# Distances copied straight into the slot table, weight transfers on another queue, and products of two batches in turns

### What does this kernel compute?

```python
x: (32, 64, 256)   ctx: (32, 256, 256)          # batch, rows, features
def _pairwise_euclidean(a, b):                   # per batch: a = 64 normalised rows, b = 256 rows
    aa = jnp.sum(a * a, axis=-1)[:, None]
    bb = jnp.sum(b * b, axis=-1)[None, :]
    return jnp.sqrt(jnp.maximum(aa + bb - 2.0 * (a @ b.T), 0.0))
def _align_one(small, large):
    D = _pairwise_euclidean(small, large)
    R = _dtw_cost(D)        # r[i,j] = d[i,j] + min(up, left, diag), row by row
    i_idx, j_idx, valid = _backtrack(R, T_small, T_large)
    ...                     # rows of small are added up along the path
# then mamba2(...) with W_in, conv, W_out and a mixture of 8 experts with W1, W2, Ws1, Ws2
```

### What does the change do?

SP copies each tile's distances from `ds` into `Dk` itself, in eight copies (four blocks, two batches), each into one partition; the HBM tensor is no longer used, and the scan waits for all copies. SP's loops are unrolled. Loads and stores of the weight pieces go from ScalarE's queue to SP's, behind the 16 other weight loads and between the look-up writes. The token statistics are taken for one quarter of the tokens, the rest at tiles 1 to 3. The products of the two batches alternate matmul by matmul.

```diff
@@ SP @@
-                    def store(n, par):
-
-                        wait(sp, a_root, n + 1)
-                        sp.dma_start(dist_rows[bass.ds(n * P, P), :], ds[:, par, :]).then_inc(dist_out[par], 16)
...
-                    for q in range(4):
+                    def store(n):
+
+                        sp.wait_ge(a_root, n + 1)
                         for g in range(BLOCKS):
-                            first = CHUNK * g + quarter * q
-                            sp.dma_start(Dk[32 * QUAD[g]:32 * QUAD[g] + 32, first:first + quarter, :],
-                                         dist[:, quarter * q:quarter * q + quarter, BI * g:BI * g + BI]
-                                         ).then_inc(dist_in[q], 16)
+                            for b in range(PAIR):
+                                row = 32 * QUAD[g] + n * PAIR + b
+                                sp.dma_start(Dk[row:row + 1, CHUNK * g:CHUNK * g + T, :],
+                                             ds[T * b:T * b + T, n % 2, BI * g:BI * g + BI]).then_inc(dist_out[n % 2], 16)
+
+
+                    tokens(0)
+                    load(0)
+                    load(1)
+                    tokens(1)
+                    load(2)
+                    tokens(2)
+                    load(3)
+                    tokens(3)
+                    for n in range(NT):
+                        if n + CR < NT:
+                            load(n + CR)
+                        store(n)
                     assert weights() == N_W
...
+                    def load_piece(i):
+                        dst, sem_ = piece_views(i)[0], raw_in[i % RAW]
+                        src = W_in.rearrange("(c p) n -> p c n", p=P)
+                        if i >= RAW:
+                            sp.wait_ge(w_diff, i - RAW + 1)
...
+                    def store_piece(i):
+                        _, upper, lower = piece_views(i)
+                        sp.wait_ge(w_lower, i + 1)
...
+                    def pieces():
+                        for i in range(PIECES):
+                            store_piece(i)
+                            if i + RAW < PIECES:
+                                load_piece(i + RAW)
+                            yield
+
+                    sp.wait_ge(a_mm, NT)
+                    for i in range(RAW):
+                        load_piece(i)
+                    work = pieces()
+                    for c in range(0, CHUNKS - 1, 2):
+                        for _ in range(3):
+                            next(work, None)
+                        look_ups(c, 2)
                     look_ups(CHUNKS - 1, 1)
@@ VectorE @@
+                    def statistics(q):
+                        tiles = range(NT // 4 * q, NT // 4 * q + NT // 4)
+                        v.wait_ge(s_x[q], 16)
+                        for t in tiles:
+                            ins = v.bn_stats(bn_a[:, t, :], X[:, t, :])
+                        ch.link(ins)
...
-                        if s % (T // 4) == 0 and s < T:
-                            v.wait_ge(dist_in[s // (T // 4)], 16 * BLOCKS)
+                        if s == 0:
+                            for par in range(2):
+                                v.wait_ge(dist_out[par], 8 * NT * BLOCKS * PAIR)
@@ ScalarE: load_piece and the stores of lower_half are taken out @@
-                    act.wait_ge(a_mm, NT)
-                    for i in range(RAW):
-                        load_piece(i)
                     work = halves()
@@ TensorE @@
-                            q = slice(T * b, T * b + T)
-                            for c in range(KC):
+                        for c in range(KC):
+                            for b in range(PAIR):
+                                q = slice(T * b, T * b + T)
                                 pe.matmul(bank[4 + par][q, 0:S], lhsT=xt[:, par, c, q], rhs=ct_t[:, par, b, c, :],
                                           start=(c == 0), stop=False)
-                            for h in range(2):
+                        for h in range(2):
+                            for b in range(PAIR):
+                                q = slice(T * b, T * b + T)
                                 mm = pe.matmul(bank[4 + par][q, P * h:P * h + P],
```

More of the change, by code:

```diff
@@ L302, in stores_before @@
             def stores_before(n, par):
-                return (n - par) * 8
+                return (n - par) * 8 * BLOCKS * PAIR
             with nc.Block() as block:
@@ L363, in tokens, with load @@
                         sp.dma_start(X[:, t, :], x_rows[:, t, :]).then_inc(s_x[q], 16)
[L365 to L370, removed]
+                    def load(n):
+                        if n >= CR:
+                            sp.wait_ge(a_c_t, (n - CR + 1) * 2)
+                            sp.wait_ge(a_mm, n - CR + 1)
+                        sp.dma_start(cr[:, n % CR], ctx_tiles[:, n * PAIR:n * PAIR + PAIR]).then_inc(ctx_in[n % CR], 16)
                     def weights():
@@ L394, in weights @@
                         return n
-                    def store(n, par):
-                        wait(sp, a_root, n + 1)
-                        sp.dma_start(dist_rows[bass.ds(n * P, P), :], ds[:, par, :]).then_inc(dist_out[par], 16)
-                    for q in range(4):
[L403 to L418, removed]
-                        for g in range(BLOCKS):
-                            first = CHUNK * g + quarter * q
-                            sp.dma_start(Dk[32 * QUAD[g]:32 * QUAD[g] + 32, first:first + quarter, :],
-                                         dist[:, quarter * q:quarter * q + quarter, BI * g:BI * g + BI]
-                                         ).then_inc(dist_in[q], 16)
+                    def store(n):
+                        sp.wait_ge(a_root, n + 1)
+                        for g in range(BLOCKS):
+                            for b in range(PAIR):
[14 more added lines that the diff above has]
+                        store(n)
                     assert weights() == N_W
@@ L432, in look_ups @@
                                          steps_.rearrange("b (u w) -> b u w", u=n)[:, :, 0:CHUNK * BI]).then_inc(s_table, 16)
-                    with sp.Fori(0, CHUNKS // 2) as c:
-                        look_ups(c * 2, 2)
-                    assert CHUNKS % 2 == 1
+                    def load_piece(i):
[3 more added lines that the diff above has]
+                            sp.wait_ge(w_diff, i - RAW + 1)
+                        if i < IN_PIECES:
+                            c, o = piece_columns(i)
+                            sp.dma_start(dst, src[:, c, o:o + PIECE]).then_inc(sem_, 16)
+                        elif i == IN_PIECES:
+                            sp.dma_start(dst.rearrange("p (c n) -> p c n", c=KC), src[:, :, 2 * INNER:PROJ]).then_inc(sem_, 16)
+                        else:
+                            e = i - IN_PIECES - 1
+                            up, down = (W1[e], W2[e]) if e < E else (Ws1, Ws2)
+                            sp.dma_start(dst[:, 0:D].rearrange("p (c h) -> p c h", c=KC),
+                                         up.rearrange("(c p) h -> p c h", p=P)).then_inc(sem_, 16)
+                            sp.dma_start(dst[:, D:2 * D], down).then_inc(sem_, 16)
@@ new lines, in store_piece @@
+                    def store_piece(i):
+                        _, upper, lower = piece_views(i)
+                        sp.wait_ge(w_lower, i + 1)
+                        if i < IN_PIECES:
+                            c, o = piece_columns(i)
+                            which, first = o // INNER, o % INNER // P
+                            sp.dma_start(w_low[first:first + PIECE // P, :, which, c, :].rearrange("u p n -> p u n"),
+                                         lower.rearrange("p (u n) -> p u n", n=P)).then_inc(low_out[i % 4], 16)
+                        elif i > IN_PIECES:
+                            e = i - IN_PIECES - 1
+                            sp.dma_start(e_upper[:, e].rearrange("p a d -> p (a d)"),
+                                         upper.bitcast(F32)).then_inc(up_out[i % 2], 16)
+                            sp.dma_start(e_lower[e].rearrange("p a d -> p (a d)"), lower).then_inc(low_out[i % 4], 16)
@@ L437, in _ @@
                     look_ups(CHUNKS - 1, 1)
+                    for k in range(2):
+                        sp.wait_ge(up_out[k], 16 * sum(up_stores(i) for i in range(k, PIECES, 2)))
+                    for k in range(4):
+                        sp.wait_ge(low_out[k], 16 * sum(low_stores(i) for i in range(k, PIECES, 4)))
                     sp.wait_ge(s_w, 16 * N_W)
@@ L445, in _, with scales @@
                     ch = Chain(v, dve_done)
[L446 to L456, removed]
+                    def statistics(q):
[4 more added lines that the diff above has]
+                        ch.link(ins)
+                        for t in tiles:
+                            ins = v.bn_aggr(mv_a[:, t, :], bn_a[:, t, :])
+                        ins.then_inc(a_norm, 1)
```

(20 more changed lines are left out.)

### What did one profiled run look like?

The page is one execution under the profiler, slowest core; times in us unless marked ns, Lnnn a source line. Parts: engine busy times, 40 slices in busy tenths (PEclk is TensorE's granted clock), DMA queues, the critical chain, the costliest instruction groups (busy, mean ns, idle before and its releaser), DMA issues.

```text
span 944.1 us, 16948 instructions
## 1 busy us (share of the span) xinstructions
PE 793.8 (84%) x5686; PEld 608.0 (64%) x5686; DVE 685.1 (73%) x1546; ACT 387.2 (41%) x768; POOL 440.0 (47%) x369
## 2 busy tenths in 40 slices
PE   4994545606899999988999898799989987999897
PEld 3772212104678887776888677578877776888676
DVE  5564858796688887579888476898875579888534
ACT  3662545400344442444444234344441344444323
POOL 4000000000169994245899512579981245899513
PEclk9997978757989999798999889999998899999979
DMA  5549656404411110042111101411120112112002
GB/s 180 194 150 202 180 156 194 157 23 148 165 35 45 46 49 31 29 129 68 45 36 46 48 12 44 145 46 37 44 69 2 34 34 67 37 44 68 1 23 67
DMA packets 79461, 73.94 MB, mean 78 GB/s; under 512 B 23177, under 2 KB 62098, under 8 KB 79250
## 3 DMA queue, kind: packets, MB, share of 16 engines
q1 hardware_dynamic: 62018, 57.21, 20.5%
q10 hardware_dynamic: 17360, 15.63, 5.1%
HBM read 58.48 MB, written 13.11 MB: 76 GB/s over the span
## 4 chain that ended last, share of the span: by engine, by line
PE 52%; issue 10%; DVE 9%; POOL 2%; ACT 1%; DMA 1%; DVEq 0%; SPq 0%; POOLq 0%; ACTq 0%
PE bank L990 13%; PE bank L938 7%; PE bank L939 7%; PE bank L940 7%; PE bank L1044 4%; PE bank L1016 3%; PE bank L1029 2%; DVE d_acc L1415 2%; PE bank L963 1%; PE bank L1122 1%; PE bank L212 1%; PE bank L1127 1%; DVE X L1521 1%; POOL d_hh_low L1303 1%; PE bank L1124 1%
## 5 line engine op out<-in xcount | busy, mean ns | idle before, releaser
L1415 DVE SCALAR_TENSOR_TENSOR d_acc<-bank,cw,d_acc 128x504 f32<-128x504 f32 (+2 forms) x192 | 140.9, 734 | 57.0 <-ACT d_acc L1184 52.3
L1256 POOL TENSOR_TENSOR d_steps<-d_da_s,tri 128x1024 fp32r<-128x1024 f32 x64 | 126.3, 1976 | 29.4 <-DVE d_da_s L1387 29.4
L1303 POOL TENSOR_TENSOR d_hh_low<-d_th,d_hh_up 128x256 fp32r<-128x256 f32 x72 | 51.6, 740 | 183.2 <-ACT d_th L1239 183.2
L990 PE MATMUL bank<-w_out,d_yg 128*128 128x256 f32 x512 | 132.2, 404 | 2.3 <-POOL d_yg L1276 2.3
L938 PE MATMUL bank<-d_XT,w_in 128*128 128x512 f32 x264 | 118.0, 447 | 11.0 <-DVE d_acc L1415 11.0
L1267 POOL TENSOR_TENSOR d_M<-d_decay,d_G 128x512 f32<-128x512 f32 x64 | 97.5, 1524 | 35.5 <-DVE d_G L1460 14.7
L990 PEld LDWEIGHTS bank<-w_out,d_yg 128*128 128x128 f32 x512 | 95.9, 197 | 20.6 <-POOL d_yg L1276 3.5
L939 PE MATMUL bank<-d_XT_low,w_in 128*128 128x512 f32 x264 | 106.9, 405 | 0.0
L940 PE MATMUL bank<-d_XT,d_w_tile 128*128 128x512 f32 x256 | 102.9, 402 | 0.0
L1184 ACT ACTIVATE d_acc<-bank,cb,cw 128x512 f32<-128x512 f32 x64 | 49.8, 778 | 126.1 <-PE bank L940 126.1
L1249 POOL MEMSET d_gate<- 128x4 f32 x1 | 0.1, 110 | 212.3 <-POOLq L306 212.3
(11 more groups left out here) (215 smaller groups left out, 1792.6 us busy)
## 6 DMA issues: line engine op xcount, KB each, us to landing
cr<-in_ctx_dram SPq DMA_DIRECT2D x32, 512.0 KB, 5.1
d_w_tile<-w_low SPq DMA_DIRECT2D x64, 256.0 KB, 2.7
d_e_tile<-e_lower SPq DMA_DIRECT2D x36, 256.0 KB, 2.7
cr<-in_L_attn_W_in_dram ACTq DMA_DIRECT2D x16, 256.0 KB, 4.3
w_low<-a_ct ACTq DMA_DIRECT2D x16, 256.0 KB, 5.0
e_upper<-cr ACTq DMA_DIRECT2D x9, 256.0 KB, 2.2
e_lower<-a_ct ACTq DMA_DIRECT2D x9, 256.0 KB, 2.6
w_e<-e_upper SPq DMA_DIRECT2D x1, 2304.0 KB, 12.2
```

The costliest lines, as they stand in the source:

```text
L990: mm = pe.matmul((p_o0, p_o1)[t // 2][:, D * (t % 2):D * (t % 2) + D], lhsT=yg[:, c % 2, P * t:P * t + P], rhs=w_out[:, c, :], start=(c == ...
L1256: pool.tensor_tensor(steps[:, c % 2], da_s[:, :, 2 * c:2 * c + 2].rearrange("p q (h o) -> p q h o", o=1).broadcast_to([P, 2 * GT, 2, T]), ...
L1415: ins = v.scalar_tensor_tensor(a, p_x[:, :].rearrange(AL, t=T)[:, :, 0:T - back], cw[:, c, k:k + 1], a, ALU.mult, ALU.add)
```

### What were the times without the change?

| what | value |
|---|---|
| median of three runs | 948.41 us (945.35 to 950.35) |
| profiled execution, its own time | 945.95 us |
| its span | 944.1 us |
| TensorE, VectorE, ScalarE, GpSimd busy | 84%, 73%, 41%, 47% |
| stretch with the alignment and the weight pieces | about 0 to 216 us |

### What happened to the run time?

Change in run time: +5.2%.

The changed kernel takes 994.76 us (991.7 to 999.51) against 946.88 us before (medians of four runs each): 1.052 times as long, 95% interval 1.048 to 1.055. All of the loss lies ahead of the grouped work.

The account below looks back on a forecast made before the run. The prediction took order on SP's queue, weight pieces behind 16 weight loads, as the strongest cost, with grouped work unchanged. Terms -3 + 32 - 13 - 7 + 4 = +13 us gave 961 us, range 936 to 980 us.

Parts of the forecast that it names:

- the cost of the copies: Distance stage: SP's eight copies and one load per tile take about 3.7 us, no less than TensorE's, so it ends nearly unchanged.
- The term of -3 us: Scan start: 3 us earlier, because the round trip through the distances tensor before the scan's first step is removed.
- the alternating products of the two batches: Distance stage: they should shorten TensorE's part, about 3.6 us a tile; no size given for the shortening.
- the pieces behind the weight loads: SP's order: ScalarE's conversion and the scan's edge copies wait behind 16 weight loads, about 35 us; +32 us.
- The other possibility: Weight list drains in about 15 us, SP keeps up, scan starts 10 us earlier: about 930 us; over 0.5% faster: 0.24.
- The late look-ups: Look-ups behind the last pieces in SP's order come late and cost about +4 us.
- ScalarE's blocked issues: ScalarE's queue: its own issues no longer block (9.63 us for one alone), about -13 us.
- part of the choice scan's wait for ScalarE: Choice scan: part of the 17.9 us it waits for ScalarE is given back, -7 us.

### Why was the prediction right in its direction and wrong in its size?

The forecast was 961 us, from a sum of +13 us over the time before; measured were 994.76 against 946.88 us.

**The main cause, named and mis-sized.** The kernel became slower because two kinds of transfers were put on SP's queue: the copies of the distances straight into the slot table, and the loads and stores of the weight pieces. Each costs more than the rest of the change gains. With both put back the kernel took 926.85 us. With only the direct copies left in it took 967.10 us, 40.3 more; with only the pieces left on SP, 960.63 us, 33.8 more. Both together cost 67.9 us (994.76 - 926.85), less than the two alone, because an earlier scan start only lengthens the wait for the pieces (41.0 us with the copies gone, 33.6 with them). The 20 us gain of the rest brings the 67.9 down to the 48 measured.

**Wrong: the cost of the copies.** The step that failed was that eight copies and one load per tile take SP about 3.7 us, hardly more than TensorE's 3.6, so that the stage ends as before and the scan starts 3 us earlier. The term took the duration of issues that stand alone (0.36 to 0.38 us) for copies that follow each other. One copy from 64 partitions into one partition held the queue for 0.62 us from start to start (4.99 us for eight), a load 0.57, and a tile took 5.66 us. The term of -3 us measured +23.2 us (first scan step at 106.50 instead of 83.34 us). The 16 loads of the slot table in the kernel before gave 0.605 us each and were the nearer row:

```profile
78.17 9.68 SPq L421 DMA_DIRECT2D Dk<-distances  x16
```

That SP's time set the tile was shown by giving half of the copies to GpSimd's queue: SP's stayed at 0.6 us each, SP waited between tiles, and the time fell to 974.29 us. The landing of the copies, for which ScalarE waits before it reuses a buffer, is the next limit and a close one: a tile then still took 4.5 us.

**Also too small: what the copies hid.** The forecast let the alternating products of the two batches shorten TensorE's part without a number. With the distances back in HBM a tile took 2.69 us instead of 3.6, and with both transfers back the scan started at 64.88 us, 18.5 us earlier than before: the earlier first tile, 7.1 us (15.09 to 8.00), and the shorter tiles, for the rest. The Trainium skill, "TensorEngine Tiling (Array Packing)", section "When to Use Tiling", gives column tiling by two for a stationary operand 64 wide. The trace agrees in kind: products into the two halves of a bank ran side by side, 1.52 us a tile instead of 2.43. In the changed kernel none of it could show, because TensorE was busy for only 12.74 of 20 us in the distance stage.

**Right: the pieces behind the weight loads.** The step was that the 16 weight loads ahead of the pieces on SP would take about 35 us and stop the scan for +32. They took 33.7 us (104.75 to 138.45), ScalarE waited 34.83 us for its first piece and the scan 33.63 us for ScalarE; all its waits for ScalarE's edge copies grew from 3.8 to 37.9 us. The other possibility, that without ScalarE's traffic the loads drain in about 15 us, did not come. Spread behind the pieces on the same queue, the same loads gave 977.62 us, 17.1 less, so the order is the larger part of this cost; with the pieces on ScalarE's queue it was another 10.5 less. The late look-ups, put at +4 us, cost 4.9.

**Wrong: what is given back.** ScalarE's blocked issues (-13 us) and part of the choice scan's wait for ScalarE (-7) were counted as two gains. They were one wait seen twice: in the kernel before, 12.2 of the choice scan's 17.9 us lay in a single wait, just after ScalarE's queue had stood at 9.63 and 3.85 us of issues.

```profile
122.47 3.85 ACTq L661 DMA_DIRECT2D w_low<-a_ct  x1
126.93 0.70 DVE L529 TENSOR_TENSOR_SCAN Nk<-mk,Wk 128x260 f16<-128x260 f16 x1 [12.18 <-ACT Wk L690]
```

The wait fell to 5.5 us, a gain of 12.4, not 20; with the pieces back on ScalarE's queue it was 19.0 again. With the measured terms the sum reads +23.2 + 34.1 - 12.4 + 4.9 = +49.8 us, of which the grouped work gives back 1.6; the spans differ by 47.8.

**Left open.** Why a copy of 16 KB between two places in SBUF holds the queue for 0.6 us. In the changed kernel it is not the moving of the bytes, for nothing moved in more than half of the time while only these copies ran. Half as many copies with twice the rows gave 989.90 us, but there single issues were held for up to 2.9 us and the bytes moved without a break, so the run does not tell whether the 0.6 us is a fixed time of each issue. Open too is why a copy landed so much later, after 5.9 us, once two queues issued.

### What carries over to other kernels?

Price a series of DMA issues by a series in the trace, start to start, not by an isolated issue, and compare it with the tile it must fit in: here 9 issues at 0.62 and 0.57 us against a tile of 3.6 us. Before moving a transfer to another queue, read what stands ahead of it there in program order, and which engine's order the consumer stands in. And look whether two gains in a sum are one wait seen from two sides.

### What did the hardware show that was not expected?

Behind weight loads of a few KB, scattered in pieces of a few bytes, a queue stood for long with almost no data moving: in the changed kernel from 120 to 140 us the DMA moved 2 GB/s at a share of 0.11 (4159 packets, 0.05 MB), while one issue took 16.93 us. The block is not that instruction's own: with the loads spread out it took 0.49 us, and the transfers behind two earlier loads took 9.91 and 8.58 us. It needs no second queue in use, since it was 16.80 us with ScalarE issuing beside SP and 16.93 without. But it goes along with a block of the other queue: in the kernel before, ScalarE's issues of 9.63 and 3.85 us stood in the same stretch as SP's 16.80 us, and with the pieces back on ScalarE 7.80 and 5.72 us stood beside SP's 7.80 and 13.98. So the time that ScalarE lost before the change may itself come from SP's weight loads; no run leaves these loads out. The Trainium skill, "DMA: Bandwidth & Descriptors", section "Rules for kernel authors", says that a last dimension that is not contiguous is lowered to one descriptor per element. That fits loads that fetch single values for each partition; no run here counts the descriptors of one load.
